# A state-space block and a two-expert layer: ScalarE and GpSimd work put in another order inside a slot

## The chip, the cores and the metric

One core of a Trainium2 chip. The metric is the device time of one launch in microseconds. Each execution runs the whole program once. The engines are TensorE (PE), its weight loads (PEld), VectorE (DVE), ScalarE (ACT), GpSimd (POOL) and SyncE (SP), which issues the DMAs.

## The reference

The input x is 16 sequences of 256 tokens with 256 features, all in float32. Two layers run in turn, each as x = x + layernorm(layer(layernorm(x))).

```python
proj = einsum('bld,ed->ble', u, W_in)                 # 256 + 2*32*64 conv rows, 256 z rows, 32 A rows
xBC, z, A_log = split(proj);  z = z + z_bias;  A_log = -softplus(A_log)
xBC = silu(conv_b + sum(xp[:, w:w + L] * conv_w[:, w] for w in range(4)))   # causal, four taps
x, B, C = split(xBC)                                  # 32 heads, 8 wide, state 64
Y = ssd(X, A_log, B, C, 128)                          # decay = exp(cumulated A, row minus column), causal
y = (Y + D * X) * silu(z)
out = (y * rsqrt(mean(y * y) + 1e-5) * rms_w) @ W_out.T
```

The second layer picks for each token one of two experts by a 2-wide gate, one with GELU and one with ReLU, both 256 to 512 to 256.

## The kernel before

**Passes.** The 16 sequences are worked off in 8 passes of two (512 tokens, `PAIRS` = 8), and then the experts follow, again in 8 passes. This text is about the first layer's passes. A pass has 32 slots (`SLOTS`), n = 0 to 31. Each slot brings one tile of 128 convolution rows through projection and convolution, and one head through its decay matrix. Slots 0 and 1 bring a tile of x as well. The heads lag behind the tiles by 11 slots (`LAG`), so that in slot n the head n - 11 is mixed, and in slots 0 to 10 the heads 21 to 31 of the pass before. Eight heads, or eight slots, make an octet.

**Each engine has its own list.** Every engine runs its own program, written out slot by slot in a function `one_pass`; nothing but semaphores ties the engines together, so an engine runs ahead as far as its waits allow. The order inside an engine's list is fixed by hand.

**The tile's way.** TensorE projects tile m into one of two PSUM banks (`project`, six matmuls, L913), once VectorE has finished the tile two before. ScalarE applies the newest tap with scale and bias (`newest_tap`, L1208). VectorE adds the other three (`taps`, L1619) and frees the bank with the last of them, which it does in the slot behind. When eight tiles are done, ScalarE applies SiLU to them, four activations of two tiles each, in slots 8q + 1 and 8q + 2 (`silu_pairs`, L1217). `silu_x` (L1222) and `silu_z` (L1230) stand in slots 9 and 18, `softplus` (L1236, L1239) in slot 3, `squares` (L1301, for the root mean square of the pass before) in slot 16.

**The head's way.** A DMA broadcasts the cumulated decay rows of two heads (`cs_rows`). GpSimd subtracts the token's own value (L1386) and selects the causal half (L1390), in place in one of eight `decay` buffers. It waits for the buffer until TensorE has finished the quad of heads that used it (`mix_quad`, L1006, every fourth slot). The select waits for its own subtraction (`s_sub`). ScalarE exponentiates (`decays`, L1244), VectorE multiplies by the scores (`mix`, L1625), TensorE multiplies by x (`mix_quad`). The eight heads of an octet are not spread evenly over ScalarE's slots: modulo 8, slot 0 takes heads 7 and 0, slot 1 head 1, slots 2 and 3 none, slots 4 to 6 heads 2 to 4, slot 7 heads 5 and 6. `last_heads` are those taken at the head of a slot, `early_heads` the others (heads 0 and 6).

**Jobs in the p_t banks.** Three PSUM banks serve transposes, state products and small products in turn. ScalarE or VectorE copies each out. ScalarE's copies (L1247) are those of B tokens (slots 3 and 4 modulo 8), the states (5), the early x (slot 11, `take_early_x`), and x tokens (15 and 31). TensorE's state product (`chunk_states`, L1043, slots 4 modulo 8) waits for the second of the B copies, and `early_transposes` (L971, slot 10) for `silu_x`.

**GpSimd's other work.** It multiplies x by decays (L1419, slot 11) and by D (L1428, slots 12 and 13), adds `y_off` (L1440, the last slot of each octet). In slots 23 to 26 it normalises the output of the pass before and adds the residual (L1402, L1446, L1407), once VectorE's `out_variance` in slot 22 is done; in slots 27 to 29 it normalises the input of the pass behind (L1455).

**Table loads.** Exponential, logarithm and SiLU use different tables of ScalarE; the compiler puts a table load ahead of an activation whose table isn't loaded. Identity, copy and square need none.

## Time and profile before

| | |
|---|---|
| runs | 1266.29 us median of 3 (1262.81 to 1268.33) |
| the profiled execution | 1262.04 us, of it span 1260.2 us |
| PE, DVE, ACT, POOL busy | 85%, 81%, 62%, 59% of the span |
| mean granted TensorE clock | 0.976 |

How to read it: the page comes from one execution. A row of its groups gives the line, engine, operation, output and inputs with their shapes and a count, then busy microseconds and the mean nanoseconds of one, then the engine's idle time just ahead of these instructions and what ended most of it. In a timeline, a row gives the start in microseconds from the span's start, the length, the engine and the line; rows that follow each other with the same form are merged (x3), and the bracket gives the idle time before and the engine whose work ended it. Back-to-back instructions overlap by some 0.05 to 0.1 us. A busy share is an average over stages with different limits.

### The profile page before, as it was taken

Reading aid. Unit: us, or ns where it says so; the run is one execution under the profiler, and the core shown is the slowest. Engines: PE = TensorE matmul, PEld = TensorE weight load, DVE = VectorE, ACT = ScalarE, POOL = GpSimd, SP = SyncE. Lnnn points to the kernel's source line nnn. Section 1 sums busy time; section 2 is a strip of 40 time slices with the busy share of each in tenths; the row PEclk is TensorE's granted clock in tenths of the full one; section 3 lists DMA queues with packets and bytes.
Section 4 is the critical chain, followed back from the end, with each engine's and each line's share of the span. In section 5 each row is a group of like instructions: output and inputs, shape, how many; then the busy total and the mean of one; then the engine's idle time right before and its main releaser. Section 6 shows DMA issues by size and latency. Waiting matters only on the chain.

```text
span 1260.2 us, 24759 instructions
## 1 busy us (share of the span) xinstructions
PE 1071.9 (85%) x9264; PEld 841.8 (67%) x9264; DVE 1020.0 (81%) x1889; ACT 784.0 (62%) x1166; POOL 743.0 (59%) x800
## 2 busy tenths in 40 slices
PE   3798889888888888888888888888888789999996
PEld 3566666666666666666666666666666568899995
DVE  7888889888988898789878988889888754776564
ACT  3576676666666666667667666666676662554452
POOL 1167446754685559455936593659365826667765
PEclk9899999999999999899999999999999888999998
DMA  5222123222321332123212221223222431113111
GB/s 206 78 85 68 68 87 109 68 68 95 117 68 54 104 108 80 55 95 102 85 51 96 100 84 62 101 85 104 72 86 70 137 91 35 50 51 89 62 35 50
DMA packets 53415, 104.29 MB, mean 83 GB/s; under 512 B 4656, under 2 KB 35760, under 8 KB 52784
## 3 DMA queue, kind: packets, MB, share of 16 engines
q1 hardware_dynamic: 53296, 102.71, 24.4%
q8 instruction: 74, 1.21, 0.4%
q14 instruction: 45, 0.37, 0.1%
HBM read 93.78 MB, written 8.91 MB: 81 GB/s over the span
## 4 chain that ended last, share of the span: by engine, by line
PE 29%; ACT 23%; POOL 20%; DVE 14%; issue 10%; DMA 2%; POOLq 0%; SPq 0%; ACTq 0%; DVEq 0%
PE p_proj L913 7%; POOL decay L1386 7%; ACT bc L1217 6%; PE p_proj L269 6%; DVE bc L1619 6%; ACT bc L1208 5%; POOL decay L1390 4%; PE p_g L269 3%; POOL u_norm L1446 3%; PE p_g L990 3%; ACT L1217 2%; ACT L1244 2%; PE p_t L269 2%; POOL u_norm L1455 2%; ACT b_tok L1247 2%
## 5 line engine op out<-in xcount | busy, mean ns | idle before, releaser
L1619 DVE SCALAR_TENSOR_TENSOR bc<-p_proj,cw,bc 128x510 f32<-128x510 f32 (+2 forms) x768 | 561.0, 740 | 120.4 <-ACT bc L1208 113.8
L1386 POOL TENSOR_TENSOR decay<-cs_rows,cs_tok 128x512 f32<-128x512 f32 x256 | 269.7, 1054 | 208.8 <-PE p_y L1006 165.0
L1208 ACT ACTIVATE bc<-p_proj,cb,cw 128x512 f32<-128x512 f32 x256 | 197.5, 771 | 157.9 <-PE p_proj L913 157.9
L913 PE MATMUL p_proj<-xh_hi,w_hi 128*128 128x512 f32 x544 | 244.0, 449 | 59.2 <-DVE bc L1619 42.5
L1244 ACT ACTIVATE decay<-decay 128x512 f32<-128x512 f32 x256 | 158.8, 627 | 146.5 <-POOL decay L1390 144.9
L913 PE MATMUL p_proj<-xh_hi,w_lo 128*128 128x512 f32 x544 | 217.6, 400 | 0.0
L913 PE MATMUL p_proj<-xh_lo,w_hi 128*128 128x512 f32 x544 | 217.4, 400 | 0.0
L1390 POOL TENSOR_SCALAR_AFFINE_SELECT decay<-decay 128x512 f32<-128x512 f32 x256 | 164.5, 642 | 59.6 <-POOL decay L1386 59.6
L1625 DVE TENSOR_TENSOR decay<-p_g,decay 128x512 f32<-128x512 f32 x256 | 174.2, 681 | 12.9 <-PE p_g L990 12.8
L913 PEld LDWEIGHTS p_proj<-xh_hi,w_hi 128*128 128x128 f32 x544 | 103.7, 191 | 121.0 <-DVE bc L1619 69.7
L990 PEld LDWEIGHTS p_g<-bc 64*128 64x128 f32 x2048 | 128.4, 191 | 79.1 <-issue 78.8
L990 PE MATMUL p_g<-bc 64*128 64x128 f32 x2048 | 152.0, 288 | 32.7 <-DVE decay L1625 32.4
L1217 ACT ACTIVATE bc<-bc 128x1024 f32<-128x1024 f32 x128 | 127.9, 1049 | 0.4
L913 PEld LDWEIGHTS p_proj<-xh_hi,w_lo 128*128 128x128 f32 x544 | 104.3, 192 | 24.9
L913 PEld LDWEIGHTS p_proj<-xh_lo,w_hi 128*128 128x128 f32 x544 | 104.7, 193 | 12.4
L1440 POOL TENSOR_TENSOR xd<-xd,y_off 128x256 f32<-128x256 f32 x32 | 23.5, 734 | 94.4 <-DVE y_off L1634 94.4
L477 DVE TENSOR_TENSOR w_lo<-xT,w_hi 128x512 fp32r<-128x512 f32 x64 | 48.8, 762 | 34.0 <-ACT w_hi L363 33.8
L1006 PE MATMUL p_y<-decay,x_pad 128*32 128x128 f32 x2048 | 69.4, 276 | 0.0
L1027 PE MATMUL p_t<-mats_sb,bc 128*128 128x128 f32 x256 | 43.3, 294 | 23.7 <-ACT bc L1217 23.7
L358 ACT ACTIVATE xT<-p_proj,bu 128x512 f32<-128x512 f32 x64 | 44.1, 688 | 31.0 <-PE p_proj L269 28.4
L1006 PEld LDWEIGHTS p_y<-decay,x_pad 128*32 128x32 f32 x2048 | 52.2, 110 | 10.0 <-issue 6.7
L1027 PEld LDWEIGHTS p_t<-mats_sb,bc 128*128 128x128 f32 x256 | 28.4, 146 | 40.6 <-issue 21.2
(168 smaller groups left out, 2042.1 us busy)
## 6 DMA issues: line engine op xcount, KB each, us to landing
cs_rows<-sums SPq DMA_DIRECT2D x128, 512.0 KB, 3.7
bc<-w_tiles SPq DMA_DIRECT2D x4, 1088.0 KB, 8.5
x_in<-u SPq DMA_DIRECT2D x8, 512.0 KB, 5.2
z_raw<-u SPq DMA_DIRECT2D x8, 512.0 KB, 4.0
x_dram<-u_norm SPq DMA_DIRECT2D x8, 512.0 KB, 3.3
x_in<-x_dram SPq DMA_DIRECT2D x8, 512.0 KB, 4.3
bc<-x_dram SPq DMA_DIRECT2D x8, 512.0 KB, 4.9
out<-bc SPq DMA_DIRECT2D x7, 512.0 KB, 3.2
```

Source lines behind the costliest of these rows:

```text
L269: r = nc.tensor.matmul(out_, x, y, start=(first and m == 0), stop=(last and m == 2))
L913: r = nc.tensor.matmul(out, x, y, start=(k == 0 and m == 0), stop=(last and m == 2))
L990: r = nc.tensor.matmul(p_g[e][:, c * P:(c + 1) * P], bc[rows, tb, c * P:(c + 1) * P], bc[rows, tb + 1, c * P:(c + 1) * P], start=True, sto ...
L1006: r = nc.tensor.matmul(p_y[32 * k:32 * (k + 1), c * P:(c + 1) * P], x_pad[:, at:at + 32], decay[:, (QUAD * t + k) % NL, c * P:(c + 1) * P] ...
L1027: r = nc.tensor.transpose(t[:, (2 * j + b) * P:(2 * j + b + 1) * P], bc[:, tb, 2 * b * P:(2 * b + 1) * P], ident)
L1208: nc.scalar.activation(dst, p_proj[m % 2][:], ACT.Identity, bias=cb[:, m:m + 1], scale=cw[:, m, TAPS - 1:TAPS]).then_inc(s_tap3, 1)
L1217: nc.scalar.activation(v, v, ACT.Silu).then_inc(s_silu, 1)
L1244: nc.scalar.activation(decay[:, g % NL], decay[:, g % NL], ACT.Exp).then_inc(s_exp, 1)
L1386: pool.tensor_tensor(v, row, cs_tok[:, i % 2, :, g].unsqueeze(2).broadcast_to([P, NBC, P]), ALU.subtract).then_inc(s_sub, 1)
L1390: pool.affine_select(out=v, in_=v, compare_op=ALU.is_ge, fill=-1e30, base=0, pattern=[[0, NBC], [1, P]], channel_multiplier=-1).then_inc(s ...
L1619: nc.vector.scalar_tensor_tensor(out=d3[:, :, shift:], in0=src[:, :, :SEQ - shift], scalar=cw[:, m, w:w + 1], in1=d3[:, :, shift:], op0=AL ...
L1625: nc.vector.tensor_tensor(decay[:, g % NL], p_g[g % 2][:], decay[:, g % NL], ALU.mult).then_inc(s_m, 1)
```

## The change

On ScalarE: in slots 3 modulo 8 the tap goes ahead of the copy and, in slots 3 and 11, of softplus and of the early x copy; softplus goes behind the copies; head 0's exponential of each octet goes behind the tap; `silu_x` moves from slot 9 to slot 10 behind the tap and ahead of the SiLU pairs; `silu_z` moves from slot 18 to slot 19, behind the tap and ahead of the copy. On GpSimd: the subtractions of heads 2 to 7 are placed one slot sooner in the list; those of one slot are all issued ahead of its selects; the power and the two halves of the output's normalisation stand ahead of slot 23's addition of y_off, with the rest one slot sooner. On VectorE: the sum of softplus moves from the end of slot 3 to slot 4, behind the last tap of slot 3's tile. Nothing is added to or taken from what is computed.

```diff
--- before.py
+++ after.py
@@ -749,7 +749,7 @@
 
         def exp_heads(n, i):
 
-            return exp_heads(0, i + 1) if n == SLOTS else last_heads(n, i) + early_heads(n, i)
+            return exp_heads(n - SLOTS, i + 1) if n >= SLOTS else last_heads(n, i) + early_heads(n, i)
 
         def quad_at(n, i):
 
@@ -1303,32 +1303,36 @@
             def one_pass(i):
                 first = i == 0
                 for n in range(SLOTS):
-                    for head in last_heads(n, i) + (early_heads(n, i) if n % QH == 0 else []):
+                    for head in last_heads(n, i):
                         decays(*head)
-                    if n == 3:
-                        softplus(i)
+                    tap_first = n % QT == 3
+                    if tap_first:
+                        newest_tap(i, seq(n), n)
+                    if n == 2 * QT + 3:
+                        silu_z(i)
                     take_octet(n, i)
                     if n == NEXT + 1:
                         take_early_x(i)
                     if n - 1 in X_TOKENS:
                         take_x(i, X_TOKENS.index(n - 1))
+                    if n == 3:
+                        softplus(i)
                     if n == 6:
                         take_cs_beyond(i)
                     if n in (12, 24):
                         take_off(i, n // HALF)
                     if n < XT:
                         newest_tap(i, 2 * n)
-                    newest_tap(i, seq(n), n)
-                    for head in early_heads(n, i) if n % QH else []:
+                    if not tap_first:
+                        newest_tap(i, seq(n), n)
+                    for head in early_heads(n, i):
                         decays(*head)
+                    if n == QT + 2:
+                        silu_x(i)
                     if n % QT in (1, 2):
                         q, h = (n // QT - 1) % QUADS, n % QT - 1
                         if n > QT or not first:
                             silu_pairs(i if n > QT else i - 1, q, h)
-                        if n == QT + 1:
-                            silu_x(i)
-                        if n == 2 * QT + 2:
-                            silu_z(i)
                     if not first and n == 2 * QT:
                         squares(i - 1)
 
@@ -1372,7 +1376,10 @@
             pool.memset(x_dec[:], 0.0).then_inc(s_init, 1)
             pool.wait_ge(s_init, 4)
 
-            def decay_exponents(i, g):
+            def decay_view(g):
+                return decay[:, g % NL].rearrange("p (c l) -> p c l", c=NBC)
+
+            def exponent(i, g):
 
                 if g % 2 == 0:
                     piece = i * PIECES + g // 2
@@ -1381,21 +1388,25 @@
                     pool.wait_ge(s_cstok, i + 1)
                 if not (i == 0 and g < NL):
                     pool.wait_ge(s_y, i * NQUAD + g // QUAD - 1)
-                v = decay[:, g % NL].rearrange("p (c l) -> p c l", c=NBC)
                 row = cs_rows[:, (i * PIECES + g // 2) % RING, g % 2].rearrange("p (c l) -> p c l", c=NBC)
-                pool.tensor_tensor(v, row, cs_tok[:, i % 2, :, g].unsqueeze(2).broadcast_to([P, NBC, P]),
+                pool.tensor_tensor(decay_view(g), row, cs_tok[:, i % 2, :, g].unsqueeze(2).broadcast_to([P, NBC, P]),
                                    ALU.subtract).then_inc(s_sub, 1)
+
+            def causal(i, g):
                 pool.wait_ge(s_sub, i * SLOTS + g + 1)
                 pool.sem_inc(s_held, 1)
-                pool.affine_select(out=v, in_=v, compare_op=ALU.is_ge, fill=-1e30, base=0,
+                pool.affine_select(out=decay_view(g), in_=decay_view(g), compare_op=ALU.is_ge, fill=-1e30, base=0,
                                    pattern=[[0, NBC], [1, P]], channel_multiplier=-1).then_inc(s_mask, 1)
 
             def exponents_at(n, i):
 
                 now = [head for head in exp_heads(n, i) if head[1] % QH == 0]
-                soon = [head for head in exp_heads(n + 1, i) if head[1] % QH]
+                soon = [head for head in exp_heads(n + 1, i) if head[1] % QH == 1]
+                soon += [head for head in exp_heads(n + 2, i) if head[1] % QH > 1]
                 for head in now + soon:
-                    decay_exponents(*head)
+                    exponent(*head)
+                for head in now + soon:
+                    causal(*head)
 
             def pow_of(out, src, done, ready, value, i):
                 pool.wait_ge(ready, value)
@@ -1463,14 +1474,14 @@
                         x_decayed(i)
                     if n in (12, 13):
                         x_skipped(i, n - 12)
-                    add_off(n, i)
                     if not first:
                         if n == 23:
                             pow_of(rstd2[:], ve2[:], s_ln2pow, s_ln2, i * 9, i)
-                        if n in (24, 25):
-                            norm_out(i - 1, n - 24)
-                        if n == 26:
+                        if n in (23, 24):
+                            norm_out(i - 1, n - 23)
+                        if n == 25:
                             add_residual(i - 1)
+                    add_off(n, i)
                     if n == 27:
                         pow_of(rstd[:], ve[:], s_lnpow, s_ln, i * 13 + 22, i)
                     if n in (28, 29):
@@ -1716,14 +1727,14 @@
                         taps(i, m - 1, 2)
                         taps(i, m - 1, 1)
                     taps(i, m - 1, 0)
+                    if n == 4:
+                        softplus_sum(i)
                     if n == SLOTS - 1:
                         take_norm(i)
                     taps(i, m, 2)
                     if n and now:
                         mix(*now)
                     taps(i, m, 1)
-                    if n == 3:
-                        softplus_sum(i)
                     if n == 12 and not first:
                         take_y_half(i - 1, 1, i)
                     if n == 28:

```

## Rows read from the trace of the kernel before

**Rows 1.** the page's costliest groups, as "how to read" says
```profile
L1619 DVE SCALAR_TENSOR_TENSOR bc<-p_proj,cw,bc 128x510 f32<-128x510 f32 (+2 forms) x768 | 561.0, 740 | 120.4 <-ACT bc L1208 113.8
...
L1208 ACT ACTIVATE bc<-p_proj,cb,cw 128x512 f32<-128x512 f32 x256 | 197.5, 771 | 157.9 <-PE p_proj L913 157.9
```

**Rows 2.** timeline of VectorE, 418 to 529 us: start, us, instruction, [idle before, releaser]
```profile
419.67 0.75 DVE L1619 SCALAR_TENSOR_TENSOR bc<-p_proj,cw,bc 128x510 f32<-128x510 f32 x1 [1.10 <-ACT bc L1208]
...
448.17 0.75 DVE L1619 SCALAR_TENSOR_TENSOR bc<-p_proj,cw,bc 128x510 f32<-128x510 f32 x1 [1.09 <-ACT bc L1208]
...
472.20 0.16 DVE L1675 TENSOR_TENSOR ve<-mv,ms 128x4 f32<-128x4 f32 x1
...
478.09 0.75 DVE L1619 SCALAR_TENSOR_TENSOR bc<-p_proj,cw,bc 128x510 f32<-128x510 f32 x1 [1.68 <-ACT bc L1208]
...
479.35 2.17 DVE L1619 SCALAR_TENSOR_TENSOR bc<-p_proj,cw,bc 128x508 f32<-128x508 f32 x3
...
506.69 2.31 DVE L1619 SCALAR_TENSOR_TENSOR xT<-p_proj,cw,xT 128x510 f32<-128x510 f32 x3 [0.51 <-ACT xT L1208]
...
524.86 0.75 DVE L1619 SCALAR_TENSOR_TENSOR bc<-p_proj,cw,bc 128x510 f32<-128x510 f32 x1 [3.51 <-ACT bc L1208]
...
527.95 0.75 DVE L1619 SCALAR_TENSOR_TENSOR bc<-p_proj,cw,bc 128x510 f32<-128x510 f32 x1 [0.24 <-ACT bc L1208]
```

**Rows 3.** timeline of ScalarE, slot 25
```profile
478.33 0.63 ACT L1244 ACTIVATE decay<-decay 128x512 f32<-128x512 f32 x1 [0.28 <-POOL decay L1390]
478.87 0.76 ACT L1208 ACTIVATE bc<-p_proj,cb,cw 128x512 f32<-128x512 f32 x1
...
482.85 0.76 ACT L1208 ACTIVATE bc<-p_proj,cb,cw 128x512 f32<-128x512 f32 x1
```

**Rows 4.** timeline of ScalarE, slot 3
```profile
520.44 1.28 ACT L1236 ACT_TABLE_LOAD   x1
...
524.05 0.77 ACT L1208 ACTIVATE bc<-p_proj,cb,cw 128x512 f32<-128x512 f32 x1
```

**Rows 5.** timeline of TensorE, 418 to 528 us
```profile
418.63 0.50 PE L913 MATMUL p_proj<-xh_hi,w_hi 128*128 128x512 f32 x1 [0.86 <-DVE bc L1619]
...
425.92 0.63 PE L971 MATMUL p_t<-mats_sb,xT 128*128 128x128 f32 x4 [0.32 <-ACT xT L1222]
...
527.40 1.08 PE L1043 MATMUL p_t<-b_tok,x_dec 128*32 128x128 f32 x16 [2.98 <-ACT b_tok L1247]
```

**Rows 6.** timeline of GpSimd, slots 23 to 25
```profile
472.80 0.73 POOL L1440 TENSOR_TENSOR xd<-xd,y_off 128x256 f32<-128x256 f32 x1 [5.52 <-DVE y_off L1634]
473.48 1.04 POOL L1402 TENSOR_TENSOR rstd<-ve,mhalf 128x4 f32<-128x4 f32 x1
474.50 1.05 POOL L1386 TENSOR_TENSOR decay<-cs_rows,cs_tok 128x512 f32<-128x512 f32 x1
...
477.66 0.63 POOL L1390 TENSOR_SCALAR_AFFINE_SELECT decay<-decay 128x512 f32<-128x512 f32 x1 [0.23 <-POOL decay L1386]
478.29 4.84 POOL L1446 TENSOR_SCALAR u_norm<-u_norm,mv,rstd 128x256 f32<-128x256 f32 x4
```

**Rows 7.** timeline of ScalarE, slots 9 to 12
```profile
420.75 0.76 ACT L1208 ACTIVATE bc<-p_proj,cb,cw 128x512 f32<-128x512 f32 x1
...
424.74 1.04 ACT L1222 ACTIVATE xT<-xT 128x1024 f32<-128x1024 f32 x1
...
429.99 1.28 ACT L1244 ACT_TABLE_LOAD   x1
```

**Rows 8.** timeline of ScalarE, slots 16 to 20
```profile
448.03 0.41 ACT L1301 ACTIVATE z_silu<-y_sum 128x256 f32<-128x256 f32 x1
...
449.63 0.62 ACT L1244 ACTIVATE decay<-decay 128x512 f32<-128x512 f32 x1
...
458.91 1.28 ACT L1244 ACT_TABLE_LOAD   x1
```

**Rows 9.** busy time by stretch behind slot 4: length, engines, PEclk, DMA, GB/s
```profile
527.00:531.00 4.00, 3.60 (x26) 2.89 (x27) 3.54 (x7) 1.82 (x4) 3.24 (x4) 0.50 0.01 4
```


## The prediction

> **What bounds the kernel now.** I read the page's costliest groups first. VectorE's three taps per tile are 561 us busy, and 113.8 us of the 120.4 us that VectorE idles ahead of them end at ScalarE's own tap; ScalarE's taps in turn idle 157.9 us for projections [rows 1]. So the two engines wait for each other in turns, and the question is who is last where. I then read the timelines of one pass (slots 8 to 31 lie at 418 to 503 us, the next pass's slots 0 to 7 at 503 to 544 us). VectorE's waits stand at few places, each ended by a tap: 1.10 us in slot 8, 1.09 us in slot 16, 1.68 us in slot 24, 0.51 us at slot 0's x tile, 3.51 us in slot 3 and 0.24 us in slot 4 [rows 2]. Elsewhere in slots 5 to 8, 13 to 16, 21 to 24 and 28 to 32 it works without a gap worth the name.
>
> The reader should see an alternation in each eight slots. Through the first four of them (two pairs of SiLU activations, two table loads, copies, exponentials) ScalarE is continuously busy and VectorE waits; through the last four VectorE is continuously busy and ScalarE waits. The ScalarE stretch starts when GpSimd delivers the mask of head 1 of the octet (slot 25: 0.28 us of idle ended by GpSimd [rows 3]) and it ends when the table for exponentials is loaded again and the second copy of B tokens is out. What is only permuted inside that stretch moves VectorE's idle time from one slot to the next; only what starts or ends it sooner or later counts.
>
> **The change part by part**, for one pass, as shift of VectorE against the time before (plus is later).
>
> *Slot 3: tap ahead of the copy and of softplus.* Before, the stretch is load, exp, load, ln from 520.44 to 523.6, the copy, and the tap at 524.05 [rows 4]. The projection is there at about 520.3, so the tap can go at 520.4, 3.6 us sooner, and the 3.51 us of VectorE's idle time vanish from slot 3. But the operations on ScalarE up to slot 4's tap are the same ones without a gap, the same count of table loads among them (the softplus pair and the reload for slot 4's exponential), so slot 4's copy and tap end where they did. VectorE starts slot 4's taps when that tap ends (now 0.24 us of idle, then about 3.7 us [rows 2]), and TensorE's 2.98 us of idle, ended by that copy, stays [rows 5]. Softplus's sum moves behind tap 0 of slot 3 on VectorE; softplus then ends near 525.0, VectorE arrives near 524.8, and TensorE takes the sums behind the state product at 528.2. I take 0; the ends are -3.5 us (if slot 4's tap came sooner by all of it) and +0.6 us (one 0.58 us copy pushed out by a reload that waits).
>
> *Slot 8 to 12.* The tap of slot 8 no longer waits for head 0's exponential: its projection ends at about 417.8, VectorE is free at 418.57, so the 1.10 us go to 0.1. GpSimd now issues sub, sub, mask, mask: per pair two 0.23 us waits go [rows 6], head 1's mask comes 0.5 us sooner and head 0's 0.8 us later. Slot 9's tap (420.75 before [rows 7]) could go 0.6 us sooner, but its projection starts at 418.63 and its six matmuls take 1.65 us [rows 5]: -0.37. Then silu_x moves behind slot 10's tap: it was done at 425.78 and is now done near 426.06, since a 0.67 us tap goes ahead of it and the stretch began 0.37 us sooner. TensorE's transposes of x wait for it (0.32 us of idle already, ended by exactly this [rows 5]) and slot 11's projection stands behind them, so that is 0.28 us later, done at 428.2. ScalarE, done with the second SiLU pair at 427.9, waits for it, and the 0.37 us are used up; tap, copy, copy then end at 430.05 where the load started at 429.99 [rows 7]. Sum for the octet: +0.07, ends -0.6 and +0.4.
>
> *Slot 16 to 20.* Again about 1 us vanishes ahead of slot 16's tap and comes back ahead of slot 17's: the four squares (1.60 us, 448.03 to 449.63 [rows 8]) used to run while head 1's mask was being made; now head 0's exponential, 0.8 us later, is ahead of them, and head 1's exponential starts at 449.8 for 449.63. silu_z goes behind slot 19's tap: that tap then waits 0.24 us for its projection, and what follows must still all be done ahead of the reload (458.91 before). With the shift brought along, +0.42 at slot 21; ends -0.5 and +0.7.
>
> *Slot 23 to 28, the part that costs.* Before: add of y_off at 472.80, power at 473.48, head 0's subtraction at 474.50, head 1's mask done at 478.29, then the four normalisations, 4.84 us, and the residual [rows 6]. They are off the path there. After: power, two normalisations (4.84 / 2 = 2.42 us), the add, then the subtractions. Power cannot start before out_variance is done at 472.36 [rows 2], so only 0.4 us of idle time ahead of the add is won for 2.42 us of work: head 0's subtraction moves by +2.0, head 1's mask by +2.0 - 0.46 = +1.5, with the octet-2 shift +1.9. ScalarE's stretch starts there: head 1's exponential was at 478.33, 0.04 us behind that mask [rows 3]. VectorE has 1.16 us of cover in slot 25 (that tap ends at 479.63 [rows 3], the third of VectorE's merged taps starts at 480.79 [rows 2]), but slot 26's tap (482.85 [rows 3]) comes through the table load and two SiLUs without a gap, and there its cover is nil. Slot 24's 1.68 us vanish, since its tap stood behind the two exponentials and not behind its projection, done near 475.1. The copy behind slot 27's tap gives 0.5 us back in that slot alone. Slot 28 comes through SiLU, B transposes and projections on TensorE: +1.9. Net of what was brought along: +1.45; ends 0 (cover holds) and +2.4.
>
> *Slot 28 to 0.* GpSimd finishes the norms for the next pass near 500.0 for 497.1, still ahead of the transposes that read them (500.8 with the shift). VectorE is dense; the x tile's tap no longer stands behind head 0's exponential: -0.5 [rows 2].
>
> Sum: 0.07 + 0.35 + 1.45 - 0.5 = +1.4 us a pass. The norms exist in seven passes (the eighth set is behind the last pass), pass 0 adds about nothing: +9.8 us. The profiled execution took 1262.04 us (span 1260.2), so 1271.8 in its terms; it is the fastest of those shown, and against the median of 1266.29 us the forecast is **1276 us**.
>
> **Clock.** In the pass shown TensorE's granted clock is 0.50 right behind its 2.98 us of idle, level 1.2 GHz [rows 9]; the same gap in other passes is not always followed by it, and where it is, the pass is 1.3 to 2.7 us longer up to slot 8. The change makes a second such gap: slot 26's projection now ends near 481.3 and the B transposes behind it start at 485.0, 3.7 us idle where there was 0.5. The Trainium skill, page "TensorE: Matmul & The Clock Gate", its rules for kernel authors, says that idle gaps between bursts of matmuls put the engine back to its lower level. By that rule each of the seven passes would pay it; by the row it is an occasional cost.
>
> **The rivals.** (A) *VectorE's idle time is truly recovered.* If the stretches on ScalarE were not the limit, slots 3, 8, 16 and 24 would give 3.51 + 1.10 + 1.09 + 1.68 = 7.4 us a pass, eight passes 59 us: 1207. For it: 113.8 us of idle ended by taps [rows 1]; against it: loads and copies without a gap up to slot 4's tap [rows 4]. Chance 0.06. (B) *Only the starts come sooner*: the 0.4 to 0.6 us by GpSimd's pairing reach the end of each of three octets, x transposes and squares delay nothing, and the two norms fit: about -1.7 us a pass, 1253. Chance 0.13. (C) *The cover in slot 25 absorbs GpSimd's delay*: +0.4 - 0.5, that is 1266. For it 1.16 us of cover; against it slot 26. Chance 0.20. (D) *The forecast, and the clock falls in slots 26 to 28 in each pass as well*: 7 x 1.3 to 2.7 = 9 to 19 us more, 1285 to 1295. It decides once TensorE's gap in slot 26 is as long as slot 4's. Chance 0.15. The forecast itself: 0.46.
>
> **Numbers.** Slower by over 0.5% (about what a measurement of this kernel can tell from no change, 6.3 us): forecast and D, 0.61; within: C, 0.20; faster: A and B, 0.19. Range 1253 to 1288: down to B, up to the near end of D. Slower alone: 1268 to 1290.
>
> **What would show it.** Slot 3: VectorE's wait under 0.5 us and slot 4's over 3 us; gone from both would be A. Head 1's mask in slot 24 about 6 us behind out_variance's end before, 7.5 us after (5.93 and 7.4 us, measured from the end of the 0.16 us addition). Slot 26's tap waiting on ScalarE's chain with VectorE idle over 1 us; if VectorE is dense there, C. TensorE idle over 3 us ahead of the transposes behind slot 26. Wrong in the whole: passes shorter than before between two silu_x.

## The result and the profile after

The changed kernel takes 1293.44 us (median of 4 runs, 1291.29 to 1294.35), the kernel before 1266.16 us (4 runs, 1262.81 to 1268.33): ratio 1.0215, with a 95% interval from 1.0189 to 1.0241. So it is 27 us slower, where 10 us were forecast. The profiled execution is the slowest of the four, 1294.35 us with a span of 1292.6 us, and the one shown of the kernel before, 1262.04 us with a span of 1260.2 us, is faster than each of its four; so the two spans differ by 32.4 us where the medians differ by 27.3 us.

The page of the kernel after, its first part, its clock row and the groups that answer to [rows 1]; the last group is ScalarE's wait for GpSimd's masks:

```profile
PE 1089.3 (84%) x9264; PEld 855.2 (66%) x9264; DVE 1021.2 (79%) x1889; ACT 784.1 (61%) x1166; POOL 738.3 (57%) x800
...
PEclk9999999899999998999899999998999978999998
...
L1630 DVE SCALAR_TENSOR_TENSOR bc<-p_proj,cw,bc 128x510 f32<-128x510 f32 (+2 forms) x768 | 560.7, 740 | 148.8 <-ACT bc L1208 141.4
...
L1208 ACT ACTIVATE bc<-p_proj,cb,cw 128x512 f32<-128x512 f32 x256 | 198.1, 774 | 283.1 <-PE p_proj L913 282.2
...
L1244 ACT ACTIVATE decay<-decay 128x512 f32<-128x512 f32 x256 | 155.0, 623 | 39.8 <-POOL decay L1398 39.4
...
L1027 PE MATMUL p_t<-mats_sb,bc 128*128 128x128 f32 x256 | 45.2, 304 | 61.2 <-ACT bc L1217 61.2
```

VectorE's taps are as busy as before, and wait 148.8 us where it was 120.4: 28 us more, most of the 32.4 us between the spans. ScalarE waits far less for masks (39.8 us; 146.5 before) and far more for projections (283.1 us; 157.9 before). The last group is new among the large ones: TensorE's B transposes wait 61.2 us for SiLU, 23.7 us before.

The mean granted clock over the whole span is 0.956, where it was 0.976. Over the passes the windows say the same. After (columns: the stretch, its length, busy time of each engine with its instructions, then PEclk):

```profile
60.00:1000.00 940.00, 799.69 (x7256) 601.49 (x7256) 789.89 (x1391) 614.39 (x910) 537.29 (x622) 0.96 0.25 82
```

and before:

```profile
60.00:1000.00 940.00, 806.64 (x7486) 606.12 (x7486) 816.23 (x1439) 633.09 (x937) 572.04 (x653) 0.99 0.25 85
```

In the records, TensorE stands at its lower level, 1.2 GHz, for 75.1 us of these 940 us, and for 26.1 us before.

**GpSimd in slots 23 and 24, after** (answers to [rows 6]; start, length, engine and line, bracket with the wait):

```profile
484.74 1.04 POOL L1413 TENSOR_TENSOR rstd<-ve,mhalf 128x4 f32<-128x4 f32 x1 [6.00 <-DVE ve L1686]
486.00 2.44 POOL L1457 TENSOR_SCALAR u_norm<-u_norm,mv,rstd 128x256 f32<-128x256 f32 x2 [0.22 <-POOL rstd L1413]
488.40 0.73 POOL L1451 TENSOR_TENSOR xd<-xd,y_off 128x256 f32<-128x256 f32 x1
489.09 2.06 POOL L1392 TENSOR_TENSOR decay<-cs_rows,cs_tok 128x512 f32<-128x512 f32 x2
491.10 1.24 POOL L1398 TENSOR_SCALAR_AFFINE_SELECT decay<-decay 128x512 f32<-128x512 f32 x2
```

The two normalisations stand ahead of the subtractions, and head 1's mask is done at 492.34. VectorE's `out_variance` addition ends at 484.66, so the mask comes 7.68 us behind it. Before it was 5.93 us, from 472.36 to 478.29.

**VectorE in slots 25 to 28, after** (answers to [rows 2]):

```profile
489.88 1.52 DVE L1630 SCALAR_TENSOR_TENSOR bc<-p_proj,cw,bc 128x508 f32<-128x508 f32 x2
493.70 0.75 DVE L1630 SCALAR_TENSOR_TENSOR bc<-p_proj,cw,bc 128x510 f32<-128x510 f32 x1 [2.31 <-ACT bc L1208]
...
497.69 0.75 DVE L1630 SCALAR_TENSOR_TENSOR bc<-p_proj,cw,bc 128x510 f32<-128x510 f32 x1 [1.20 <-ACT bc L1208]
...
501.71 0.75 DVE L1630 SCALAR_TENSOR_TENSOR bc<-p_proj,cw,bc 128x510 f32<-128x510 f32 x1 [1.24 <-ACT bc L1208]
...
506.55 0.75 DVE L1630 SCALAR_TENSOR_TENSOR bc<-p_proj,cw,bc 128x510 f32<-128x510 f32 x1 [1.87 <-ACT bc L1208]
```

**TensorE behind slot 26's projection, after:**

```profile
492.71 0.40 PE L913 MATMUL p_proj<-xh_hi,w_lo 128*128 128x512 f32 x1
497.13 1.09 PE L1027 MATMUL p_t<-mats_sb,bc 128*128 128x128 f32 x4 [4.02 <-ACT bc L1217]
497.87 0.78 PE L913 MATMUL p_proj<-xh_hi,w_hi 128*128 128x512 f32 x1
498.44 0.63 PE L913 MATMUL p_proj<-xh_lo,w_hi 128*128 128x512 f32 x1
```

**ScalarE at the start of its stretch and in slot 28, after:**

```profile
491.78 1.22 ACT L1244 ACTIVATE decay<-decay 128x512 f32<-128x512 f32 x2 [3.54 <-POOL decay L1398]
...
500.90 0.78 ACT L1208 ACTIVATE bc<-p_proj,cb,cw 128x512 f32<-128x512 f32 x1 [1.35 <-PE p_proj L913]
```

The late mask makes the exponentials, the tap, the table load and the first two SiLUs late, and the transposes wait 4.02 us for them. Behind that wait the projection's matmuls take 0.63 us each instead of 0.40. The first window below is the one with these matmuls, the second one begins 2.3 us behind it:

```profile
497.00:500.70 3.70, 3.57 (x10) 2.57 (x10) 2.75 (x4) 2.54 (x3) 3.24 (x5) 0.50 0.71 192
503.00:507.00 4.00, 4.00 (x59) 2.93 (x59) 2.09 (x4) 2.85 (x6) 2.54 (x3) 1.00 0.12 48
```

The clock is at half there, and ScalarE waits 1.35 us for the projection ahead of slot 28's tap (at 500.90). It is so in all seven passes behind this 4.0 us wait. Two more places fall to half: slot 4 behind its 2.98 us wait, in seven passes of seven (before: in three), and slots 10 and 11 in four of seven.

**Shifts.** By how many microseconds VectorE's first tap of a slot starts later than before, counted from slot 7 of the same pass. The first column is the three passes whose clock stays up in slots 10 and 11; the other four have about 1.4 us more from slot 12 on, and +5.1 to +6.0 in slot 28. The second column is an experiment below, the same kernel with TensorE kept busy in its gaps:

| slot | measured | clock up throughout (after_fill_all) | forecast |
|---|---|---|---|
| 12 | +0.17 | +0.12 | +0.07 |
| 21 | +0.5 | +0.5 | +0.42 |
| 26 | +2.3 | +2.2 | +1.9 |
| 27 | +3.2 | +1.9 | +1.4 |
| 28 | +3.7 | +2.2 | +1.9 |

### The profile page after: what moved, and what is told of

The parts are those of the page before. It is cut to its first block, busy times and chain, and to the rows that moved or that the text cites. A ratio compares the mean times of both kernels' runs of the same rounds, so it can differ in the third digit from the quotient of the medians.

```text
span 1292.6 us, 24759 instructions
## 1 busy us (share of the span) xinstructions
PE 1089.3 (84%) x9264; PEld 855.2 (66%) x9264; DVE 1021.2 (79%) x1889; ACT 784.1 (61%) x1166; POOL 738.3 (57%) x800
## 4 chain that ended last, share of the span: by engine, by line
PE 36%; ACT 23%; DVE 21%; issue 11%; POOL 7%; DMA 1%; ACTq 0%; POOLq 0%; SPq 0%; DVEq 0%
PE p_proj L913 11%; DVE bc L1630 9%; PE p_proj L269 6%; ACT bc L1217 5%; ACT bc L1208 5%; PE p_g L990 4%; ACT L1217 3%; PE p_g L269 3%; DVE decay L1636 2%; PE p_y L1006 2%; PE p_t L269 2%; ACT decay L1244 2%; ACT L1244 2%; PE p_t L1027 2%; POOL decay L1392 2%
## 5 line engine op out<-in xcount | busy, mean ns | idle before, releaser
L1630 DVE SCALAR_TENSOR_TENSOR bc<-p_proj,cw,bc 128x510 f32<-128x510 f32 (+2 forms) x768 | 560.7, 740 | 148.8 <-ACT bc L1208 141.4
L1208 ACT ACTIVATE bc<-p_proj,cb,cw 128x512 f32<-128x512 f32 x256 | 198.1, 774 | 283.1 <-PE p_proj L913 282.2
L913 PE MATMUL p_proj<-xh_hi,w_hi 128*128 128x512 f32 x544 | 248.5, 457 | 55.8 <-DVE bc L1630 42.1
L913 PE MATMUL p_proj<-xh_lo,w_hi 128*128 128x512 f32 x544 | 221.0, 406 | 0.0
L913 PE MATMUL p_proj<-xh_hi,w_lo 128*128 128x512 f32 x544 | 220.5, 405 | 0.0
L1244 ACT ACTIVATE decay<-decay 128x512 f32<-128x512 f32 x256 | 155.0, 623 | 39.8 <-POOL decay L1398 39.4
L1398 POOL TENSOR_SCALAR_AFFINE_SELECT decay<-decay 128x512 f32<-128x512 f32 x256 | 160.3, 639 | 30.8 <-POOL decay L1392 30.8
L990 PEld LDWEIGHTS p_g<-bc 64*128 64x128 f32 x2048 | 131.8, 196 | 58.3 <-issue 56.9
L990 PE MATMUL p_g<-bc 64*128 64x128 f32 x2048 | 155.9, 294 | 10.0 <-DVE decay L1636 9.9
L1027 PE MATMUL p_t<-mats_sb,bc 128*128 128x128 f32 x256 | 45.2, 304 | 61.2 <-ACT bc L1217 61.2
L1006 PEld LDWEIGHTS p_y<-decay,x_pad 128*32 128x32 f32 x2048 | 53.1, 111 | 10.2 <-issue 6.8
```

Of the source, the lines that this page charges most:

```text
L913: r = nc.tensor.matmul(out, x, y, start=(k == 0 and m == 0), stop=(last and m == 2))
L990: r = nc.tensor.matmul(p_g[e][:, c * P:(c + 1) * P], bc[rows, tb, c * P:(c + 1) * P], bc[rows, tb + 1, c * P:(c + 1) * P], start=True, sto ...
L1006: r = nc.tensor.matmul(p_y[32 * k:32 * (k + 1), c * P:(c + 1) * P], x_pad[:, at:at + 32], decay[:, (QUAD * t + k) % NL, c * P:(c + 1) * P] ...
L1027: r = nc.tensor.transpose(t[:, (2 * j + b) * P:(2 * j + b + 1) * P], bc[:, tb, 2 * b * P:(2 * b + 1) * P], ident)
L1208: nc.scalar.activation(dst, p_proj[m % 2][:], ACT.Identity, bias=cb[:, m:m + 1], scale=cw[:, m, TAPS - 1:TAPS]).then_inc(s_tap3, 1)
L1244: nc.scalar.activation(decay[:, g % NL], decay[:, g % NL], ACT.Exp).then_inc(s_exp, 1)
```

## The experiments

Twelve kernels. They are named by what they hold of the change: N the norms and the residual sooner, P the subtractions sooner and ahead of the selects, H head 0's exponential behind the tap, S the tap first in slots 3 modulo 8 with softplus, X `silu_x` later, Z `silu_z` later. "Fill" is a few matmuls whose result nobody reads, put on TensorE ahead of a job's own matmuls, which overwrite it. The last column is the granted clock of the profiled execution. The kernel before came at 1266.16 us beside the kernel after and at 1263.8 to 1264.3 us beside the experiments, so a difference between kernels of different sets is good to some 2 us.

| kernel | contents | median us | ratio (95%) | mean clock |
|---|---|---|---|---|
| before | | 1264.1, 1263.8, 1264.3 (in three sets) | 1 | 0.976 |
| norms_alone | N | 1283.89 | 1.0164 (1.0134 to 1.0194) | 0.967 |
| norms_back | P H S X Z | 1264.78 | 1.0002 (0.9984 to 1.0019) | 0.975 |
| slot3_alone | S | 1265.34 | 1.0016 (0.9997 to 1.0036) | 0.977 |
| after_fill26 | all, fill in slot 26 | 1273.74 | 1.0083 (1.0052 to 1.0114) | 0.979 |
| fill26_few | the same, a third of the fill | 1285.0 | 1.0175 (1.0155 to 1.0194) | 0.964 |
| silu_x_back | N P H S Z | 1281.93 | 1.0146 (1.0128 to 1.0163) | 0.963 |
| after_fill_all | all, fill in slots 4, 10, 11, 26 | 1265.25 | 1.0009 (0.9995 to 1.0022) | 0.985 |
| norms_alone_fill | N, fill in slot 25 | 1275.84 | 1.0097 (1.0077 to 1.0118) | 0.977 |
| before_fill4 | fill in slot 4 | 1256.34 | 0.9943 (0.9928 to 0.9958) | 0.981 |
| pair_head0 | P H | 1258.5 | 0.9954 (0.994 to 0.9967) | 0.973 |
| pair_head0_fill4 | P H, fill in slot 4 | 1254.38 | 0.9922 (0.9902 to 0.9942) | 0.977 |
| pair_sq_fill4 | the same, squares in slot 15 | 1248.01 | 0.9879 (0.9857 to 0.99) | 0.975 |

### Which part costs: norms_alone and norms_back

```diff
-                    add_off(n, i)
                     if not first:
                         if n == 23:
                             pow_of(rstd2[:], ve2[:], s_ln2pow, s_ln2, i * 9, i)
-                        if n in (24, 25):
-                            norm_out(i - 1, n - 24)
-                        if n == 26:
+                        if n in (23, 24):
+                            norm_out(i - 1, n - 23)
+                        if n == 25:
                             add_residual(i - 1)
+                    add_off(n, i)
```

norms_alone is the kernel before with this, norms_back the kernel after without it.

> The kernel before with one part alone: GpSimd's power and two normalisations of slot 23 ahead of the addition of y_off, the rest one slot sooner. Theory 1 (a late start of ScalarE's stretch, and a clock drop where TensorE's gap grows): head 1's mask of the last octet comes 2.42 - 0.4 = 2.0 us later, but slot 24's tap still stands behind head 0's exponential, so VectorE and TensorE shift together, TensorE's gap behind slot 26's projection stays at about 0.5 us and the clock does not drop there: +2.0 us in each of seven passes, 1278 to 1282 us. Rival 2 (the moved work costs by itself all that the change cost): 1290 us or more. Rival 3 (cover of 1.16 us absorbs part): 1266 to 1273 us.

> The changed kernel with the norms and the residual put back behind the addition of y_off. Theory 1: the 3.7 us gap of TensorE behind slot 26's projection goes, with it the clock drop there; what is left is +0.1 and +0.35 us in the first octets, -0.5 in each of slots 25 and 0, and the clock drops at slots 10 to 11 in some passes (1.4 us in four of seven): 1262 to 1273 us. Rival 2, that ScalarE's and GpSimd's other moves carry a large part of the 27 us: 1280 us or more.

norms_back came at 1264.78 us, as expected: with everything but the norms the kernel is level with before, and 28.7 us below the kernel after. norms_alone came at 1283.89 us, past the 1278 to 1282 that its expectation gave on the ground that TensorE's clock would not fall. It fell. Head 0's exponential still stood ahead of slot 24's tap there, so the late mask hit slot 24 first. VectorE in slot 24, and TensorE behind it:

```profile
488.78 0.75 DVE L1628 SCALAR_TENSOR_TENSOR bc<-p_proj,cw,bc 128x510 f32<-128x510 f32 x1 [3.98 <-ACT bc L1208]
```

```profile
490.27 1.12 PE L990 MATMUL p_g<-bc 64*128 64x128 f32 x7 [3.76 <-DVE decay L1634]
...
490.00:494.00 4.00, 3.73 (x21) 3.20 (x22) 3.79 (x7) 3.60 (x4) 3.92 (x4) 0.57 0.00 0
```

VectorE's wait, 1.68 us before [rows 2], is 3.98 us. TensorE runs dry for 3.76 us, and behind that its clock is at half in seven passes of seven. So the norms alone cost about 20 us, by the same two steps at another slot.

### Slot 3: slot3_alone

```diff
-                    if n == 3:
-                        softplus(i)
+                    tap_first = n % QT == 3
+                    if tap_first:
+                        newest_tap(i, seq(n), n)
                     take_octet(n, i)
...
+                    if n == 3:
+                        softplus(i)
```

> The kernel before with one part alone: in slots 3, 11, 19 and 27 ScalarE's tap ahead of the copies, softplus behind the copy, its sum on VectorE in slot 4. Theory 1: VectorE's 3.51 us of waiting in slot 3 go and come back in slot 4 (0.24 becomes about 3.5), since ScalarE's work up to slot 4's tap is the same: 1262 to 1270 us, no change. Rival A (VectorE's idle time is recovered): -3.5 us a pass, 1238 us.

It came at 1265.34 us, no change. VectorE in slots 3 and 4:

```profile
530.50 0.29 DVE L1600 SCALAR_TENSOR_TENSOR sp<-a_log,a_abs 128x128 f32<-128x128 f32 x1 [0.82 <-ACT a_abs L1239]
533.59 0.75 DVE L1628 SCALAR_TENSOR_TENSOR bc<-p_proj,cw,bc 128x510 f32<-128x510 f32 x1 [2.81 <-ACT bc L1208]
```

Slot 3's wait of 3.51 us [rows 2] has gone, and 0.82 + 2.81 = 3.63 us stand in the next slot. The wait is moved, not removed. The kernel after shows the same two waits (0.82 and 2.80 us).

### The clock in slot 26: after_fill26 and fill26_few

```diff
+            def filler(t, slot, body):
+                for _ in range(FILL.get(slot, 0) if 0 < body < PAIRS else 0):
+                    nc.tensor.matmul(t[:], w_hi[:, 0, 0:P], xh_hi[:, 0], start=True, stop=True)
...
                 t = open_job(f"BT{q}{h}{tag}", body)
+                filler(t, (2, 3, 10, 11, 18, 19, 26, 27)[(2 * (q + 1) + h) % 8], body)
```

Twelve such matmuls ahead of slot 26's transposes fill the wait nearly to its end; four leave most of it. Neither changes who waits for whom.

> The changed kernel with 12 matmuls of 512 columns more on TensorE in slot 26 of passes 1 to 7, ahead of the B transposes and into their bank, which overwrite them: about 2.8 us of useless work in a gap of 3.7 us. Theory 1 (half of what the last octet lost is the clock drop behind that gap): no drop in slots 26 to 28, 1.7 us or more back in each of seven passes, 1274 to 1282 us. Rival 2 (the late start alone costs it all, the clock is a bystander): 1291 to 1295 us or slower by what the added work pushes out.

> The changed kernel with 4 instead of 12 added matmuls in slot 26: about 0.9 us of the 3.7 us gap filled, 2.8 us of idle left, about what TensorE idles ahead of slot 4's state product, where the clock fell in 3 of 7 passes before. Theory 1 (the idle stretch sets the clock): drops in some of the seven passes and not in all, 1276 to 1290 us. Rival (any useless work there helps by something else, as by an earlier write to the bank): 1274 us as with 12. Rival (clock falls regardless of so little): 1291 us or more.

Twelve give 1273.74 us, 19.7 us less than the kernel after and just below the 1274 to 1282 expected. TensorE in slot 26 and the windows around it:

```profile
484.19 2.91 PE L1024 MATMUL p_t<-xh_hi,w_hi 128*128 128x512 f32 x12
488.28 0.66 PE L1034 MATMUL p_t<-mats_sb,bc 128*128 128x128 f32 x4 [1.18 <-ACT bc L1225]
488.69 0.48 PE L913 MATMUL p_proj<-xh_hi,w_hi 128*128 128x512 f32 x1
...
483.00:487.00 4.00, 4.00 (x18) 3.00 (x16) 2.02 (x4) 3.95 (x5) 3.92 (x4) 1.00 0.00 0
487.00:491.00 4.00, 2.73 (x21) 2.05 (x22) 2.76 (x5) 4.00 (x6) 3.77 (x4) 1.00 0.40 128
```

and VectorE there:

```profile
484.94 0.75 DVE L1638 SCALAR_TENSOR_TENSOR bc<-p_proj,cw,bc 128x510 f32<-128x510 f32 x1 [2.31 <-ACT bc L1216]
...
488.93 0.75 DVE L1638 SCALAR_TENSOR_TENSOR bc<-p_proj,cw,bc 128x510 f32<-128x510 f32 x1 [1.20 <-ACT bc L1216]
...
495.68 0.75 DVE L1638 SCALAR_TENSOR_TENSOR bc<-p_proj,cw,bc 128x510 f32<-128x510 f32 x1 [1.28 <-ACT bc L1216]
```

The waits of 2.31 us in slot 25 and 1.20 us in slot 26 are those of the kernel after to the hundredth: they come ahead of the fall, and the fill leaves them. The clock stays at 1.00, and the 1.24 us in slot 27 is gone. Slot 28 is 2.2 us late, not 3.7, in the passes whose clock stays up in slots 10 and 11 (forecast: 1.9). With four matmuls, 2.99 us of idle remain, five passes of seven fall to half again, and the time is 1285.0 us, inside its range.

Not all of the 19.7 us is slot 26: in this kernel slot 4 falls in three passes instead of seven, and slots 10 and 11 in two instead of four. From slot 21 to slot 28 VectorE takes 182.4 us in the seven passes together, 195.8 us in the kernel after: 13.4 us are won there.

### The other places: silu_x_back and after_fill_all

silu_x_back puts `silu_x` at slot 9 again. after_fill_all has fill in four places: 10 matmuls ahead of slot 4's state product, 4 ahead of slot 10's transposes, 3 ahead of those of x and 12 in slot 26.

```diff
-                    if n == QT + 2:
-                        silu_x(i)
                     if n % QT in (1, 2):
...
                             silu_pairs(i if n > QT else i - 1, q, h)
+                    if n == QT + 1:
+                        silu_x(i)
```

> The changed kernel with silu_x put back to slot 9 behind the SiLU pairs. Theory 1: TensorE's transposes of x and slot 11's projection no longer stand behind it; the gap of TensorE there shrinks and the clock drops of slots 10 and 11 (four of seven passes, 1.4 us each) go, and the octet wins 0.4 us: 1283 to 1289 us. Rival (silu_x is a bystander): 1291 to 1295 us.

> The changed kernel with useless matmuls in four gaps of each of passes 1 to 7: 10 in slot 4, 4 and 3 in slot 10 ahead of the B and the x transposes, 12 in slot 26. Theory 1 (of the 27 us, some 10 are late starts and the rest is clock): nearly no half-clock stretch left among the slots, 1262 to 1269 us, that is 5 to 10 below the one filled in slot 26 alone (1273.7). Rival (the drops at slots 4 and 10 are hidden behind ScalarE): 1272 to 1275 us.

silu_x_back gave 11.5 us, 1 us more than the far end of what was expected. TensorE waits for `silu_x` in the kernel after for 0.98 us where it was 0.32 [rows 5], and the window beside it has the clock down:

```profile
436.62 0.66 PE L971 MATMUL p_t<-mats_sb,xT 128*128 128x128 f32 x4 [0.98 <-ACT xT L1222]
...
436.00:440.00 4.00, 3.38 (x12) 2.38 (x14) 2.31 (x4) 2.41 (x4) 0.00 (x0) 0.64 0.01 4
```

Between slots 7 and 21 VectorE takes 9.1 us less in silu_x_back, in the seven passes together: 0.5 us in each pass because `silu_x` is no longer late, and 1.4 us in each of the four whose clock fell; another 2.2 us come from shorter stretches at half in slots 26 to 28. That the 0.98 us alone brings the clock down isn't shown. A wait of 1.46 us stands just ahead of it, before slot 10's B transposes, in each kernel with head 0's exponential behind the tap (0.8 us before). Where this one stands and the wait for `silu_x` is 0.32 us, the clock falls in no pass of silu_x_back and pair_head0, and in five of pair_head0_fill4.

after_fill_all came at 1265.25 us, in its range. The whole change, with TensorE kept busy in its gaps, is 28.2 us faster than without, and level with before:

```profile
60.00:1000.00 940.00, 839.88 (x7640) 634.25 (x7641) 810.21 (x1432) 631.46 (x936) 563.12 (x648) 1.00 0.25 84
```

### What the clock costs before, and with the norms alone: before_fill4 and norms_alone_fill

before_fill4 is the kernel before with 10 matmuls ahead of the state product in slot 4; norms_alone_fill is norms_alone with 12 ahead of the scores in slot 25.

```diff
                 t = open_job(f"ST{q}{tag}", body)
+                filler(t, (12, 20, 28, 4)[q], body)
```

> The kernel before with 10 matmuls more in slot 4 of passes 1 to 7, ahead of the state product and into its bank: about 2.3 us of useless work in the 2.98 us gap. Theory 1: the clock drops behind that gap (3 of 7 passes in the profiled run, 5.5 us together) go, 1258 to 1261 us and less spread from run to run. Rival (the drops there cost nothing that is not hidden, or the matmuls delay the state product): 1264 to 1270 us.

> The kernel before with the norms moved alone, and 12 useless matmuls in slot 25 of passes 1 to 7 ahead of the scores, in the bank of the next job. In norms_alone VectorE waits 3.98 us in slot 24 for 1.68 before, 2.3 us by seven is 16 us of its 20; TensorE idles 3.7 us ahead of the scores and the clock is halved behind it. Theory 1: the clock part goes, 1278 to 1281 us. Rival (the clock part is larger than that because it feeds the drops of slot 4 too): 1272 to 1277 us.

before_fill4 is 7.5 us faster than before, more than expected: the three passes with half clock in slot 4 have gone. Between 60 and 1000 us it stands at half for 12.6 us, where before has 26.1 us; what is left lies elsewhere, so this fill doesn't free the kernel of it. norms_alone_fill came at 1275.84 us, in its rival's range, but not by that rival's reason: slot 4 falls in five passes where it fell in six, and VectorE takes about as long there. From slot 21 to 28 it takes 171.4 us in the seven passes before, 195.6 us in norms_alone and 186.8 us with the fill. So about 9 us are the clock behind slot 24, and the 2.2 us a pass that are left are the delay.

### What is worth keeping: pair_head0, pair_head0_fill4, pair_sq_fill4

pair_head0 is the kernel before with the subtractions ahead of the selects and head 0's exponential behind the tap. pair_sq_fill4 adds the fill in slot 4 and takes the squares a slot sooner, since they stood between head 1's mask and its exponential.

```diff
-                for head in now + soon:
-                    decay_exponents(*head)
+                for head in now + soon:
+                    exponent(*head)
+                for head in now + soon:
+                    causal(*head)
...
-                    if not first and n == 2 * QT:
+                    if not first and n == 2 * QT - 1:
                         squares(i - 1)
```

> The kernel before with two parts of the change: GpSimd's subtractions sooner and in pairs ahead of their selects, and head 0's exponential behind the tap. Nothing else moves. By the working of the prediction: -0.37 us in the first octet (nothing waits for silu_x longer), about 0 in the second (squares), -0.5 in the last, -0.5 at slot 0: -1.3 us in each of seven passes, 1254 to 1258 us where the kernel before has 1264 to 1266. Rival: TensorE's gaps grow where VectorE comes sooner, and clock drops take it back: 1262 to 1268.

> The kernel before with the subtractions in pairs, head 0's exponential behind the tap, and 10 useless matmuls in slot 4's gap. In pair_head0 (1258.5) the clock fell behind that gap in 6 of 7 passes, 1.0 to 2.7 us each: 1248 to 1252 us. Rival (the two gains overlap): 1255 to 1258 us.

> The same with the four squares in slot 15 in place of slot 16, where ScalarE waits for head 0's mask with nothing to do. The stretch of the second octet then starts at head 1's mask and not 1.6 us behind it, as far as slot 17's projection allows (it was 1.36 us ahead of the tap): -1.0 to -1.3 us more in each of seven passes, 1240 to 1245 us. Rival (squares land on slot 15's or 16's tap instead, or clock drops take it back): 1248 to 1252 us.

pair_head0 came at 1258.5 us, half a microsecond past what was expected; slot 12 is 0.33 us sooner than before. It differs from norms_back by S, X and Z, and S alone is worth nothing, so the later `silu_x` and `silu_z` cost about 6 us; `silu_z` was never moved alone. The fill gave 4 us more, less than the 1248 to 1252 expected and inside neither range: the clock then fell in five passes of seven behind the wait of 1.46 us in slot 10. The squares gave another 6.4 us, which is past the 1240 to 1245 expected and at the near end of the rival's range (clock falls take it back): in five passes the clock falls behind a 2.2 us wait in slot 25, behind which it never falls in pair_head0_fill4. ScalarE in slots 15 and 16 of that kernel:

```profile
441.23 0.20 ACT L1309 ACTIVATION_READ_ACCUMULATOR z_silu<-y_sum 128x1 f32 x1
441.32 0.63 ACT L1252 ACTIVATE decay<-decay 128x512 f32<-128x512 f32 x1
442.80 0.78 ACT L1216 ACTIVATE bc<-p_proj,cb,cw 128x512 f32<-128x512 f32 x1 [0.85 <-PE p_proj L913]
443.96 1.22 ACT L1252 ACTIVATE decay<-decay 128x512 f32<-128x512 f32 x2 [0.39 <-POOL decay L1406]
```

The squares end at 441.4, ahead of slot 16's tap, and both exponentials start behind head 1's mask, with 0.39 us of idle ended by GpSimd, and only slot 17's tap stands between them and the table load. Before, the four squares ran from 448.03 to 449.63 and head 1's exponential followed [rows 8]. At 1248.01 us (5 runs, 1245.22 to 1251.65) this is the best of all, 16 us below the kernel before.

## Why the prediction was wrong

**What failed.** The step on the clock. The sum gives the gap in slot 26 no price: its four terms are shifts of work alone, and the fall of the clock was set aside as "an occasional cost". The rival D, "the forecast, and the clock falls in slots 26 to 28 in each pass as well", had 0.15 and 1285 to 1295 us; the kernel takes 1293.44. Its sign was that TensorE's wait in slot 26 is as long as slot 4's: it is 4.02 us against 2.98. The gap was forecast well enough (3.7 us), but how often the clock would fall was read off slot 4 in the passes before, three of seven. Behind the longer gap it fell in seven of seven. The Trainium skill, page "TensorE: Matmul & The Clock Gate", section "Why this matters for your kernels", warns that idle gaps between bursts of matmuls put the engine back to its lower level; the prediction weighed this against that row. The trace agrees for the gap in slot 26 (0.50 behind 4.02 us, each pass). For shorter gaps the outcome varies: the clock fell behind the 2.98 us in slot 4 in 2 to 7 passes of seven, depending on the kernel.

**The sum.** Filled against filled, 1265.25 - 1256.34 = +8.9 us, where the forecast's own terms gave +9.8. Read from the starts of VectorE's taps in the same two kernels, over the seven passes: +3.1 us from slot 7 to 21 (forecast: 7 x 0.42 = 2.9), +11.0 from slot 21 to 28 (7 x 1.45 = 10.2), -3.4 from slot 28 to the next slot 7 (7 x -0.5 = -3.5). So the shifts of work were forecast well, and what the clock adds is the rest: 28.2 us are won by filling after, 7.5 us (9.8 us beside the first median) by filling before, 18 to 21 us between them.

Where it lies shows in the same starts. The kernel after is longer than after_fill_all by 6.0 us from slot 7 to 21 (slots 10 and 11, four passes), by 13.3 us from slot 21 to 28 (slot 26, 1.5 to 2.4 us in each pass) and by 10.6 us from slot 28 to slot 7 (slot 4; before loses 6.3 us there). D's price of 1.3 to 2.7 us a pass for slot 26 holds. That its range holds the time as well is in part luck: slots 10 and 11, and slot 4 in seven passes instead of three, are not in it. The fills took away the effect on the clock and left VectorE's waits of 2.31 and 1.20 us, which come ahead of it, as they were; so this is shown, up to the few us by which the fills might shift other things.

**Step by step.**

- *Slot 3, 0.* Right. 3.51 us went, 3.63 us came in the next slot; alone it changes the time by a ratio of 1.0016, which is within the noise.
- *Slots 8 to 12, +0.07.* +0.17 where the clock stays up, so nearly right. TensorE waits 0.98 us for `silu_x` where 0.32 + 0.28 = 0.6 us was forecast, and in four passes of seven the clock falls there, +1.58. That was not in the sum. `silu_x` at slot 9 is worth 11.5 us, of which about 6 are these falls, 3.5 its own lateness and 2 shorter stretches at half in slots 26 to 28.
- *Slots 16 to 20, +0.35.* The running sum at slot 21 is +0.5, forecast +0.42. Right.
- *Slots 23 to 28, +1.45.* The mechanism is right, and a small term was missing. The mask comes 7.68 us behind out_variance's end, forecast 7.4 to 7.5: the normalisation waits 0.22 us for the power just ahead of it, as the selects do for their subtractions in [rows 6]. +2.3 at slot 26 for +1.9. Slots 27 and 28 were forecast at +1.4 and +1.9; they come at +3.2 and +3.7, and with the clock up at +1.9 and +2.2.
- *Slot 0, -0.5.* Right where slot 4 is filled: from slot 28 to slot 7 it is 46.7 us in after_fill_all, 47.3 us in most passes of before_fill4. In the kernel after, the falls in slot 4 hide it.
- *Rival A* is refuted: VectorE's idle time rose from 120.4 to 148.8 us. The prediction's list of VectorE's waits leaves out 1.34 us in slot 10 and 0.99 us in slot 28 of the same pass; its sum doesn't rest on them. *Rival B*'s gains are real in parts (pair_head0, -5.3 us); its claim that the two norms fit is refuted by norms_alone. *Rival C*, that slot 25's cover absorbs the delay, holds for that slot alone: VectorE comes to slot 25 only 1.1 us late, its 2.31 us wait there being in part slot 24's 1.68 us moved on. In slot 26 there is no cover, and the 1.20 us wait and the +2.3 us there refute the rival.

**What stays open.** Why the same 2.98 us gap in slot 4 brings the clock down in two passes of one kernel and in seven of another, and the 1.46 us in slot 10 in none or in five. The traces list the falls; what else the chip weighs was not isolated.

## What to carry to other kernels

When two engines wait for each other in turns, a tap put ahead of other work inside a stretch in which its engine is dense only moves the other's wait to the next slot. Look for what starts the stretch, here a GpSimd mask. In the last octet 2.4 us of work that was off the path was put ahead of that mask, and this was the dearest part of the change. In the second octet the squares stood between the mask and its exponential, and moving them was a cheap gain. When a change makes a gap on TensorE longer, give the fall of the clock behind it a price in the sum: in this kernel it came in each pass behind 3.8 and 4.0 us and in a varying number of passes behind 3.0, 2.2 and 1.5 us. Matmuls that nobody reads, put into such a gap, test it, and here they are a gain (7.5 us in the kernel before).

## What the runs showed of the hardware

- In how many passes of seven the clock is at half around the end of a gap on TensorE, by the length of the gap:

| gap | passes of seven |
|---|---|
| 4.0 us (slot 26) | 7 after and in silu_x_back |
| 3.76 us (norms_alone) | 7 |
| 3.0 us (slot 26, fill26_few) | 5 |
| 2.98 us (slot 4) | 3 before; 7 after and in silu_x_back and fill26_few; 6 in norms_alone and pair_head0; 5 in norms_alone_fill; 4 in slot3_alone; 3 in after_fill26; 2 in norms_back |
| 2.2 us (slot 25) | 5 in norms_back and pair_sq_fill4; 3 in pair_head0; 0 in pair_head0_fill4 |
| 1.46 us (slot 10) | 5 in pair_head0_fill4; 4 in pair_sq_fill4; 0 in pair_head0 and silu_x_back |
| 1.46 us, then 0.98 us (slot 10) | 4 after; 3 in fill26_few; 2 in norms_back and after_fill26 |

In norms_back the 2.2 us gap has this window beside it:

```profile
476.00:480.00 4.00, 3.74 (x18) 2.81 (x20) 3.25 (x6) 2.40 (x4) 4.00 (x5) 0.61 0.00 0
```

- The delay of a fall behind a wait on the path goes on: the projections arrive late for ScalarE (a wait of 1.35 us at 500.90 in the kernel after), and with them the next taps: slot 28 is 3.7 us late instead of 2.2. Over a pass one fall in slot 26 is worth 1.5 to 2.4 us.
- With one gap filled, the clock can fall behind a shorter one (slot 10's 1.46 us: no pass of pair_head0, five of pair_head0_fill4); filling four places left half clock in 3.4 of 940 us, from 75.1.
